# Image loads, a subtracted channel, and one multiply moved to ScalarE in a two-layer MetaFormer kernel

## The chip, the cores and the metric

The kernel runs on one core of one Trainium2 chip. The metric is the device time of one execution in microseconds (us). A core has five engines that run side by side, each with its own instruction stream in program order: PE (TensorE, matrix multiplies), DVE (VectorE), ACT (ScalarE), POOL (GpSimd) and SP (SyncE, which here only issues DMA transfers). They wait for each other through semaphores.

## The reference

The input is x, float32, 4 images of 128 channels and 128 x 128 pixels. Two layers follow, each of a convolution block and a token block, all float32:

```python
x = x + L0_conv(_ln_c(x))        # deformable 3x3 convolution, 128 -> 128 channels
t = _to_tokens(x)                # [4, 16384 tokens, 128]
t = t + L0_ffn(_ln_t(t))         # router softmax, top 2 of 8 experts:
#   sum over the two of p_k * (token @ expert_w[e_k] + expert_b[e_k])
x = _from_tokens(t, x)
x = x + L1_conv(_ln_c(x))        # fft2, a channel mix with alphas and betas, real part of ifft2
t = _to_tokens(x)
t = t + L1_ffn(_ln_t(t))         # 64 experts, each takes its 8 best tokens of an image
x = _from_tokens(t, x)
```

`_ln_c` and `_ln_t` are layer norms over the 128 channels of a pixel: the mean over the channels is taken off and the result is divided by the standard deviation.

## The kernel before

The program runs three large stages one after the other: `phase_a` (the deformable convolution), `phase_bc` (the first token block, and the Fourier block with the gate of the second) and `phase_de` (the experts of the second, and the turn to the output). A group, written G, is 4 image rows, that is 512 pixels. There are NG = 128 groups.

All engines of a stage walk through one list of (step, group) pairs: `order_a` writes it with time slots, `order_b` with the table STEP, in which each step of a group has a lag in rounds. In round s an engine does, in the order of STEP, its part of every step for the group s minus the lag. What stands later in STEP is issued later on the same engine.

`phase_a`. SP loads a group's pixels (L635). PE turns it to pixels x channels (L351), DVE takes its mean and variance (L483, L486), POOL the scale (L554 to L560), ACT writes the normalised pixels (L423) and stores them in DRAM with a border (L432). From there SP loads "windows" of image rows (L655 to L660, 16 DMAs each) into 4 buffers. PE samples a "quad" of output rows from two windows with weights that DVE and POOL build (L528, L568) and DVE transposes (L537). It then multiplies the samples with the 3x3 weights `wcv` (L409), and DVE adds the pixels of the input (L543) and SP stores the sum as `x1d` (L678). The offsets of the convolution need a sum over neighbouring pixels, for which SP shifts tiles (L643, L645, step "shift"). Windows are issued in `order_a` at a quad's slot, in a loop over all that are free; the first four come together at the first quad.

`phase_bc`. The router, expert, Fourier and gate weights are centred over the input channels at the start (L1045 to L1049, L1177 to L1183), so a constant over the channels of a pixel changes no product with them. In a round:

- "read": PE multiplies x1 with `iw`, 128 columns of identity and 8 of router weights, which gives the turned pixels and the logits (L1062). DVE takes statistics (L1196), ACT copies the logits (L1116).
- "scales": POOL makes the three sets of 1/standard deviation of this round, in a chain of eight dependent operations, L1302 to L1318; the last is a power. The chain waits for the statistics and for `pp` of the round before.
- "weights": DVE waits for that scale, then multiplies the logits with it (L1204), finds the two best experts and their weights and ends with `pp` (L1247), which PE turns (L1066), ACT copies and SP writes to DRAM (L1332). Between these small operations stand four "products" of another group (L1173): the weights, spread over 128 partitions by a DMA (L1337), times the pixels x1.
- "experts", "experts2": PE multiplies the products with the expert weights, eight times 512 columns (L1076, L1079), and once more with the expert biases `ebm` (L1081), whose input `pb` has its own DMA (L1345, step "spread_b").
- "mixed": DVE adds x1 (L1254). "turn2": PE turns the sum, ACT copies it (L1133), DVE takes statistics (L1259) and SP stores it.
- "fourier": PE multiplies a mirrored copy with `al`. "x3": DVE multiplies the result with a scale and adds the stored pixels, four times 128 columns (L1268), and takes statistics (L1275). "norm3": ACT scales (L1146). "gate", "best", "sums": PE, ACT and DVE find the best eight tokens of each expert (L1281, L1283).

Of the kernel before, what the change touches and what calls it, by code (L numbers as in the profile page):

```python
# [46 lines left out]
def setup_phase(nc, ctx, ins, k):  # L47
    sem = lambda n: ctx.enter_context(nc.semaphore("s_" + n))
    filled, loaded, w_in, summed, centred = (
        sem(n) for n in ("filled", "loaded", "w_in", "summed", "centred"))  # L50
    T = ctx.enter_context(nc.psum_tensor("s_t", [128, 162], F32))

    with nc.Block() as block:
        @block.vector
        def _(e):
# [7 lines left out]
            e.wait_ge(centred, 1)  # L63
# [7 lines left out]
        @block.sync  # L71
        def _(e):
            e.dma_start(k["wraw"][:, :], ins["wof"][:, :]).then_inc(w_in, 16)
            e.dma_start(k["ident"][:, :], ins["ident"][:, :]).then_inc(loaded, 16)
            e.dma_start(k["wcv"][:, :, :], ins["wcv"][:, :, :]).then_inc(loaded, 16)
            e.dma_start(k["cx"][:, :, :], ins["cx"][:, :, :]).then_inc(loaded, 16)
            e.dma_start(k["cy"][:, :, :], ins["cy"][:, :, :]).then_inc(loaded, 16)
            e.wait_ge(loaded, 64)
            e.wait_ge(w_in, 16)
    retire(nc, (filled, loaded, w_in, summed, centred))  # L80
# [12 lines left out]
NEXT = {"ew": [128, 8, 128], "iw": [128, 136], "ebm": [128, 128], "rb": [128, 8], "al": [128, 128],  # L93
# [66 lines left out]
def order_a():  # L160
# [17 lines left out]
    for s in range(-5, NG + 3):  # L178
# [35 lines left out]
        if 0 <= Z < NG:  # L214
# [6 lines left out]
            put(t0 + 5, "clip", Z)  # L221
        if 0 <= s - 2 < NG:
            for t, slot in enumerate((4, 5, 6, 7, 8, 9, 10, 11, 11)):
                put(t0 + slot, "out", s - 2, t)
            put(t0 + 12, "residual", s - 2)
            put(t0 + 13, "x1_out", s - 2)
    out = []
    windows = 0
    for slot in range(-12, end + 20):
        if slot in samples:  # L230
            Q = samples[slot]
            while windows < B * NHALF and (windows < NWH or last_quad(windows - NWH) < Q):
                out.append(("window", windows))
                windows += 1
            out.append(("sample", Q))
# [7 lines left out]
def phase_a(nc, ctx, ins, k, xtp, offd, x1d):  # L243
# [15 lines left out]
    xo = S("a_xo", [128, 2, 512])  # L259
    P = lambda name, shape: ctx.enter_context(nc.psum_tensor(name, shape, F32))  # L260
# [25 lines left out]

    x_in = [sem(f"x_in{i}") for i in range(NX)]
    tn_out = [sem(f"tn_out{i}") for i in range(NTN)]
# [182 lines left out]
    def vector(e):  # L471
        w = Once(e)
        e.memset(oc[:, :], 0.0)
        e.memset(sx[:, :, :, :], 0.0)
        e.memset(zs[:, :, :, :, :], 0.0)
        e.memset(tt[:, :, 2304:2306], 0.0).then_inc(filled, 1)
        for o in order:
# [61 lines left out]
            elif o[0] == "residual":  # L539
                G = o[1]  # L540
                w.wait_ge(conv_out, G + 1)
                w.wait_ge(x1_out[G % 2], 16 * (G // 2))
                e.tensor_tensor(xo[:, G % 2, :], OB[:, :], xin[:, G % NX, :], ALU.add).then_inc(x1_ready, 1)  # L543

    def gpsimd(e):
        w = Once(e)
        for o in order:
# [13 lines left out]
            elif o[0] == "prod" and o[1] % 2 == 1:  # L561
# [9 lines left out]
                                ALU.mult).then_inc(weighed_pool, 1)  # L571
            elif o[0] == "zsum":
# [55 lines left out]
    def sync(e):  # L628
        w = Once(e)
        for o in order:  # L630
# [6 lines left out]
            elif o[0] == "shift":  # L637
# [4 lines left out]
                for p, n in ((0, 112), (112, 15)):  # L642
# [3 lines left out]
                                ).then_inc(shifted[G % 2], 16)  # L646
            elif o[0] == "window":
# [91 lines left out]
def far_rows(nc, ins, k, xtp, offd, x1d):  # L739


    with ExitStack() as ctx:
# [6 lines left out]
        g = S("f_g", [128, 9, 4, 128]); sT = S("f_sT", [128, 9, 128]); xo = S("f_xo", [128, 128])  # L749
        PT = [ctx.enter_context(nc.psum_tensor(f"f_pt{i}", [128, 512], F32)) for i in range(3)]  # L750
        PO = ctx.enter_context(nc.psum_tensor("f_po", [128, 512], F32))
        started = ctx.enter_context(nc.semaphore("f_started"))
        with nc.Block() as block:
# [6 lines left out]
            def _(e):  # L760
                e.memset(bb[:, :], float(3 * PC + 3))
                e.wait_ge(started, 16)
# [18 lines left out]
        def row(b, y):  # L781
            with nc.Block() as block:
                @block.sync
                def _(e):
                    e.dma_start(orow[:, :], offd[:, bass.ds(b * (H * 18) + y * 18, 18)]).then_inc(off_in, 16)
                    e.dma_start(xr[:, :], ins["x"][bass.ds(b * 128, 128), bass.ds(y * W, W)]).then_inc(x_in, 16)
                    e.wait_ge(added, 1)
                    e.dma_start(x1d[bass.ds(b * 128, 128), bass.ds(y * W, W)], xo[:, :]).then_inc(row_out, 16)
                    e.wait_ge(off_in, 16)
                    e.wait_ge(x_in, 16)  # L790
# [23 lines left out]
                def _(e):  # L814
# [38 lines left out]
                    for t_ in range(9):  # L853
                        e.tensor_scalar(g[:, t_, 0, :], g[:, t_, 0, :], wt[:, 0, t_:t_ + 1], None,
                                        ALU.mult).then_inc(summed, 1)
                        for j in range(1, 4):
# [3 lines left out]
                                                   op0=ALU.mult, op1=ALU.add).then_inc(summed, 1)  # L860
                    e.wait_ge(convolved, 1)
                    e.wait_ge(x_in, 16)
# [40 lines left out]
NX1, NPB, NPT, NPC = 9, 3, 4, 2  # L903
STEP = (("load", -3), ("load2", LAG - 2), ("read", 0), ("turn2", 6), ("fourier", LAG), ("turn3", LAG + 2),
        ("store2", 6), ("turn_p", 2), ("experts", 4), ("p_out", 2), ("scales", 1), ("best", LAG + 3), ("mixed", 5),
        ("stats1", 0), ("stats2", 6), ("x3", LAG), ("store3", LAG), ("spread", 2), ("spread_b", 3), ("norm3", LAG + 1),
        ("gate", LAG + 2), ("experts2", 4), ("place", 5), ("sums", LAG + 3), ("weights", 1), ("turn_scale", 7),
        ("collect", LAG + 4))
NS = NG + LAG
# [29 lines left out]
def order_b():  # L939
    out = [("load", G) for G in range(3)]  # L940
    for s in range(NG + LAG + 5):
# [44 lines left out]
def phase_bc(nc, ctx, ins, k, x1d, x2d, x3d, pd):  # L986

    S = lambda name, shape, dt=F32: ctx.enter_context(nc.sbuf_tensor(name, shape, dt))
    ew, iw, ebm, rb, al, gw, gb, rev = (k[n] for n in ("ew", "iw", "ebm", "rb", "al", "gw", "gb", "rev"))
    x1 = S("b_x1", [128, NX1, 4, 128]); P = S("b_P", [128, NPB, 4, 8, 128]); xf = S("b_xf", [128, NU, 4, 128])  # L990
    st = S("b_st", [128, 2, 12, 6]); ss = S("b_ss", [128, 2, 3, 12]); rs = S("b_rs", [128, 2, 12])
    lr = S("b_lr", [128, 2, 4, 8]); lg = S("b_lg", [128, 2, 4, 8]); mx = S("b_mx", [128, 2, 4, 8])
# [3 lines left out]
    pT = S("b_pT", [128, NPT, 128]); pb = S("b_pb", [128, NPC, 512])  # L996
# [12 lines left out]
    summed_w, centred, collected = (sem(n) for n in ("summed_w", "centred", "collected"))  # L1009
# [4 lines left out]
    lr_ready, nm_ready, exp_ready, x_free, xa_ready, placed, tn3_ready, tnT3_ready, summed = (  # L1014
        sem(n) for n in ("lr_ready", "nm_ready", "exp_ready", "x_free", "xa_ready", "placed", "tn3_ready", "tnT3_ready", "summed"))

    cleared, stats1, stats2, stats3, r_step, lm_ready, w_step, p_ready, z_ready, x2_ready, x3_ready, \
        top_ready, best_ready = (sem(n) for n in (
            "cleared", "stats1", "stats2", "stats3", "r_step", "lm_ready", "w_step", "p_ready", "z_ready",
            "x2_ready", "x3_ready", "top_ready", "best_ready"))  # L1020

    s_step, scaled = sem("s_step"), sem("scaled")
# [4 lines left out]
    pb_in = [sem(f"pb_in{i}") for i in range(NPC)]  # L1027
# [850 lines left out]
```

## Time and profile before

| | |
|---|---|
| time, median of 3 runs | 3831.25 us (3818.33 to 3839.85) |
| the profiled execution | 3841.43 us |
| its span | 3839.4 us |
| PE busy | 3610.1 us (94%) |
| DVE busy | 2961.2 us (77%) |
| ACT busy | 1557.2 us (41%) |
| POOL busy | 1465.1 us (38%) |
| granted PE clock, share of full | 0.953 |

`phase_a` runs from about 7 us to 1955 us of the span, `phase_bc` from about 1962 to 3535, `phase_de` from there to the end. Busy shares over the whole span mix these stages, so each is read by itself. A row of the timeline gives the start of an instruction, its duration, engine, line and tiles; in brackets stands how long the engine had been idle before it and who ended that. DVE rows that follow each other overlap a little, so the time from start to start is what an instruction takes up.

### The profile page before, as it was taken

What the parts mean: (1) busy time and instruction counts of PE and PEld (TensorE: products, weight loads), DVE (VectorE), ACT (ScalarE), POOL (GpSimd) and SP (SyncE); (2) the same over time, 40 slices, a digit from 0 to 9 for tenths busy, and PEclk for the clock granted to TensorE, in tenths of its full rate; (3) what the DMA queues carried; (4) which work ended last, traced back from release to release, by engine and by line L of the source; (5) the groups of instructions that cost most, each with busy time, mean ns of one, the idle gap of its engine ahead of it and who ended that gap; (6) DMA issues with size and microseconds to landing.
All of it is one profiled execution on the core that took longest, in us unless ns stands there. A gap on an engine that the chain in (4) does not pass through costs nothing. (4 is left out here: it accounts for less than half of the span.)

```text
span 3839.4 us, 89557 instructions
## 1 busy us (share of the span) xinstructions
PE 3610.1 (94%) x30999; PEld 2413.2 (63%) x30999; DVE 2961.2 (77%) x9816; ACT 1557.2 (41%) x4565; POOL 1465.1 (38%) x2661
## 2 busy tenths in 40 slices
PE   4999999999999999999969999999999999996668
PEld 3777667777667766777645666666666666664445
DVE  4777767777677676777748999999999999996634
ACT  3444444444444444444302433443443344344234
POOL 3445444454444444545413333333333333333210
PEclk7999999999999999999979999999999999998755
DMA  5545455444554554544437777777777777885789
GB/s 107 113 105 119 106 99 107 107 114 105 103 104 103 118 104 100 107 107 104 76 120 262 275 274 275 270 277 268 269 272 281 274 273 268 286 304 162 264 317 394
DMA packets 651556, 719.00 MB, mean 187 GB/s; under 512 B 102640, under 2 KB 534128, under 8 KB 634720
## 3 DMA queue, kind: packets, MB, share of 16 engines
q1 hardware_dynamic: 545632, 639.30, 55.7%
q10 hardware_dynamic: 104448, 71.85, 6.3%
q8 instruction: 249, 4.08, 0.4%
q14 instruction: 203, 1.66, 0.2%
q0 software_dynamic: 1024, 2.10, 0.2%
HBM read 521.06 MB, written 181.50 MB: 183 GB/s over the span
## 5 line engine op out<-in xcount | busy, mean ns | idle before, releaser
L409 PE MATMUL a_sb<-a_sr,wcv 128*128 128x512 f32 (+3 forms) x2820 | 1053.4, 515 | 1.9 <-issue 1.1
L391 PEld LDWEIGHTS a_sb<-a_tt,a_win 32*128 32x128 f32 x19008 | 643.1, 187 | 151.2 <-issue 151.2
L391 PE MATMUL a_sb<-a_tt,a_win 32*128 32x144 f32 (+1 forms) x19008 | 661.9, 292 | 53.0 <-DMA a_win<-xtp 24.8
L409 PEld LDWEIGHTS a_sb<-a_sr,wcv 128*128 128x128 f32 x2820 | 493.6, 191 | 335.7 <-issue 290.5
L1173 DVE TENSOR_TENSOR b_P<-b_P,b_x 128x1024 f32<-128x1024 f32 x512 | 620.3, 1212 | 0.0
L468 ACT COPY a_sr<-a_sb 128x432 f32<-128x432 f32 (+14 forms) x1172 | 363.0, 389 | 435.9 <-PE a_sb L391 435.9
L496 DVE COPY a_sr<-a_sb 128x432 f32<-128x432 f32 (+14 forms) x1172 | 419.3, 413 | 153.8 <-PE a_sb L391 143.9
L1076 PE MATMUL b_z<-b_P,b_ew 128*128 128x512 f32 x1024 | 461.9, 594 | 0.0
L1079 PE MATMUL b_z<-b_P,b_ew 128*128 128x512 f32 x1024 | 460.3, 592 | 0.0
L1302 POOL TENSOR_TENSOR b_ss<-b_st 128x12 f32<-128x12 f32 (+2 forms) x139 | 30.0, 215 | 1049.8 <-DVE b_pp L1247 963.3
L423 ACT ACTIVATE a_tn<-a_sb,a_rs 128x128 f32<-128x128 f32 x512 | 192.4, 456 | 577.8 <-POOL a_rs L560 577.8
L537 DVE STREAM_TRANSPOSE a_tt<-a_sx 128x576 f32<-128x576 f32 x520 | 401.9, 774 | 16.7 <-POOL a_sx L568 8.0
L543 DVE TENSOR_TENSOR a_xo<-a_sb,a_xin 128x512 f32<-128x512 f32 x128 | 88.6, 692 | 406.0 <-PE a_sb L409 406.0
L568 POOL TENSOR_TENSOR a_sx<-a_hh 128x576 f32<-128x576 f32 x260 | 308.8, 1188 | 24.3 <-DVE a_tt L537 24.3
L1079 PEld LDWEIGHTS b_z<-b_P,b_ew 128*128 128x128 f32 x1024 | 194.6, 190 | 194.1 <-issue 188.0
L1318 POOL TENSOR_TENSOR b_rs<-b_ss,mhalf 128x12 f32<-128x12 f32 (+2 forms) x139 | 302.0, 2172 | 11.0 <-POOL b_ss L1314 0.2
L1076 PEld LDWEIGHTS b_z<-b_P,b_ew 128*128 128x128 f32 x1024 | 188.5, 194 | 184.4 <-issue 184.4
L1146 ACT ACTIVATE c_tn<-c_x,b_rs 128x128 f32<-128x128 f32 x512 | 163.7, 390 | 242.3 <-POOL b_rs L1318 242.2
L450 ACT ACTIVATE a_yr<-a_sb,zero,a_rs 128x162 f32<-128x162 f32 (+2 forms) x594 | 226.4, 467 | 58.7 <-ACT a_tn L423 58.7
L359 PEld LDWEIGHTS a_sb<-wof,a_xin 128*128 128x128 f32 x1024 | 171.7, 196 | 85.0 <-issue 78.4
L615 POOL COPY a_oc<-a_on 128x72 f32<-128x72 f32 x112 | 27.9, 249 | 489.5 <-DVE a_on L508 489.5
L554 POOL TENSOR_SCALAR a_rs<-a_mv 128x4 f32<-128x4 f32 x128 | 71.1, 556 | 355.2 <-DVE a_mv L486 354.8
(186 smaller groups left out, 5284.7 us busy)
## 6 DMA issues: line engine op xcount, KB each, us to landing
b_P<-pd SPq DMA_DIRECT2D x128, 2048.0 KB, 7.6
a_win<-xtp SPq DMA_DIRECT2D x2144, 36.0 KB
a_xin<-in_x SPq DMA_DIRECT2D x128, 256.0 KB, 3.4
xtp<-a_tn ACTq DMA_DIRECT2D x128, 256.0 KB, 5.7
x1d<-a_xo SPq DMA_DIRECT2D x128, 256.0 KB, 4.6
b_x<-x1d SPq DMA_DIRECT2D x128, 256.0 KB, 7.6
x2d<-b_xa SPq DMA_DIRECT2D x128, 256.0 KB, 3.4
pw<-x3d SPq DMA_DIRECT2D x128, 256.0 KB, 6.6
```

What stands on the lines that cost most here:

```text
L391: t = e.matmul(d[:, 0:3 * m_, t0:3, NU_ * i:NU_ * i + nx], win[32 * q:32 * q + 32, half_of(Q, j) % NWH, NWIN // 3 * h + i, :], m, start=(j ...
L409: t = e.matmul(ob[:, r:r + m, :], k["wcv"][:, 3 * (2 - kr) + kx, :], rows[:, :, t_, :], start=(t_ == 0 and r == 0), stop=(t_ == 8))
L423: a = e.activation(tn[:, G % NTN, r, :], TK[:, r, :], ACT.Identity, bias=rs[:, G % 2, r:r + 1], scale=rs[:, G % 2, 4 + r:5 + r])
L450: a = e.activation(yr[:, d:d + 216 * m].rearrange("p (k f) -> p k f", f=216)[:, :, 0:54], YB[r // 2][:, r % 2, 54 * kr:54 * (kr + m)].rear ...
L468: a = e.copy(d, v)
L496: a = e.tensor_copy(d, v)
L537: e.transpose(tt[:, Q % NTP, 0:2304].rearrange("p (j a t x) -> p a t j x", j=2, a=4, t=9)[:, n - quad(Q)[0]], sx[:, n % NST, :, :].rearran ...
L568: e.tensor_tensor(sx[:, n % NST, :, 0:NI * NJ].rearrange("p t (j i) -> p t j i", j=NJ), hh[:, G % 2, i, :, None, 0:NI].to_broadcast([128, ...
L1076: e.matmul(ZE[u][:, :, :], ew[:, x, :], P[:, G % NPB, :, x, :], start=(x == 0), stop=False)
L1079: e.matmul(ZE[u][:, :, :], ew[:, x, :], P[:, G % NPB, :, x, :], start=False, stop=False)
L1173: t = e.tensor_tensor(v, v, x1[:, G % NX1, r, None, :].to_broadcast([128, 8, 128]), ALU.mult)
L1318: e.tensor_tensor(rs[:, u, c], ss[:, u, 2, c], k["mhalf"][:, c], ALU.pow).then_inc(scaled, 1)
```

## The change

- The windows 0 to 3 are issued one by one in the four steps before the first quad, and later ones at most one at a quad's slot and one five slots after it.
- Channel 0 is taken off all other channels. In the setup DVE takes column 0 of `wcv` off the other 127; a new step "load0" loads channel 0 of the input into 127 partitions of `xz`, and POOL subtracts it ("level", 128 x 512). What `phase_a` stores has channel 0 itself and the differences of the others from it.
- In `phase_bc` the identity in `iw` has no row 0, its router row 0 is zero, and a column 136 copies channel 0 to `lr`. Row 0 of x1 is free: POOL multiplies variance (plus the small constant) with 1/standard deviation, `pp` carries the result, and a new DMA writes it to row 0 of x1. Row 0 of the products is then the plain expert weight, and row 0 of `ew` holds the expert bias, so the ninth product, `ebm`, `pb` and "spread_b" go. Before "mixed" POOL sets row 0 of x1 to zero ("clear"). ACT adds channel 0 back while it copies (four times 128 columns).
- "x3" is split: ACT scales (four times 128 columns, from PSUM), and DVE adds once over 512 columns ("x3_sum") a round later. "stats3" and all that follows move one round later.

The diff, cut to its core:

```diff
 setup_phase
-            e.wait_ge(centred, 1)
+            e.wait_ge(wcv_in, 16)
+            e.tensor_tensor(k["wcv"][:, :, 1:128], k["wcv"][:, :, 1:128],
+                            k["wcv"][:, :, 0:1].to_broadcast([128, 9, 127]), ALU.subtract).then_inc(centred, 1)
+            e.wait_ge(centred, 2)
 order_a
+        if 0 <= s - 1 < NG:
+            put(t0 + 6, "load0", s - 1)
         if 0 <= s - 2 < NG:
+            put(t0 + 4, "level", s - 2)
...
+    for h in range(NWH):
+        put(steps[h - 4] + 6, "window", h)
-    windows = 0
+    windows = NWH
     for slot in range(-12, end + 20):
-        if slot in samples:
-            Q = samples[slot]
-            while windows < B * NHALF and (windows < NWH or last_quad(windows - NWH) < Q):
+        for t in (slot, slot - 5):
+            if t in samples and windows < B * NHALF and last_quad(windows - NWH) < samples[t]:
                 out.append(("window", windows))
                 windows += 1
...
 phase_a, gpsimd
+            elif o[0] == "level":
+                G = o[1]
+                w.wait_ge(filled, 1)
+                w.wait_ge(x0_in[G % 2], 32 * (G // 2 + 1))
+                w.wait_ge(convolved, 2 * G + 2)
+                e.tensor_tensor(xin[:, G % NX, :], xin[:, G % NX, :], xz[:, G % 2, :], ALU.subtract
+                                ).then_inc(levelled, 1)
 phase_a, sync
+            elif o[0] == "load0":
...
+                for c, n in ((16, 112), (1, 15)):
+                    e.dma_start(xz[c:c + n, G % 2, :],
+                                ins["x"][b * 128, 4 * q * W:4 * q * W + 512].partition_broadcast(n)
+                                ).then_inc(x0_in[G % 2], 16)
 STEP
+STEP = (("load", -3), ("load2", LAG - 2), ("read", 0), ("clear", 4), ("turn2", 6), ("fourier", LAG), ("turn3", LAG + 3),
+        ("store2", 6), ("turn_p", 2), ("experts", 4), ("p_out", 2), ("scales", 1), ("best", LAG + 4),
+        ("x3_sum", LAG + 1), ("mixed", 5), ("stats1", 0), ("stats2", 6), ("stats3", LAG + 1), ("x3", LAG), ("store3", LAG + 1), ("spread", 2),
+        ("norm3", LAG + 2), ("gate", LAG + 3), ("experts2", 4), ("place", 5), ("sums", LAG + 4), ("weights", 1),
+        ("turn_scale", 7), ("collect", LAG + 5))
 phase_bc, tensor
+        w.wait_ge(weights_ready, 1)
+        w.wait_ge(eb_in, 16)
...
-                w.wait_ge(pb_in[G % NPC], 16 * (G // NPC + 1))
-                e.matmul(ZE[u][:, :, :], ebm[:, :], pb[:, G % NPC, :], start=False, stop=True).then_inc(mixed, 1)
 phase_bc, scalar
-                e.copy(xa[:, G % 3], T2[:, :, :]).then_inc(xa_ready, 1)
+                w.wait_ge(lr_ready, G + 1)
+                for r in range(4):
+                    t = e.activation(xa[:, G % 3, r, :], T2[:, r, :], ACT.Identity, bias=lr[:, G % NLR, r, 8:9])
+                t.then_inc(xa_ready, 1)
+            elif stage == "x3":
...
+                for r in range(4):
+                    t = e.activation(x3t[:, G % 3, r, :], ZC[:, r, :], ACT.Copy, scale=rsr[:, G, 3 - r:4 - r])
+                t.then_inc(x3_scaled, 1)
 phase_bc, vector
             w.wait_ge(P_in[G % NPB], 16 * (G // NPB + 1))
+            w.wait_ge(x1_in[G % NX1], 32 * (G // NX1) + 32)
...
-                    e.tensor_tensor(pp[:, u, 0:64].rearrange("p (a r x) -> p a r x", a=2, r=4),
...
+                    e.tensor_tensor(pp[:, u, 0:32].rearrange("p (r x) -> p r x", r=4), pm[:, u, :, :],
...
-            elif stage == "x3":
...
-                for r in range(4):
-                    t = e.scalar_tensor_tensor(out=x3t[:, G % 3, r, :], in0=ZC[:, r, :],
...
+            elif stage == "x3_sum":
                 w.wait_ge(x2_in[G % 3], 16 * moves(G))
+                w.wait_ge(x3_scaled, G + 1)
+                e.tensor_tensor(x3t[:, G % 3], x3t[:, G % 3], x2r[:, G % 3], ALU.add).then_inc(x3_ready, 1)
 phase_bc, gpsimd
                 e.tensor_tensor(rs[:, u, c], ss[:, u, 2, c], k["mhalf"][:, c], ALU.pow).then_inc(scaled, 1)
+                if G < NG:
+                    w.wait_ge(scaled, G + 1)
+                    w.wait_ge(p_turned, G - 1)
+                    e.tensor_tensor(pp[:, u, 32:36], ss[:, u, 2, 4:8], rs[:, u, 4:8], ALU.mult).then_inc(std_ready, 1)
+            elif stage == "clear":
+                w.wait_ge(z_ready, G + 1)
+                e.memset(x1[0:1, G % NX1], 0.0).then_inc(cleared, 1)
 phase_bc, sync
+        w.wait_ge(centred, 5)
+        e.dma_start(ew[0:1, :, :], ins["eb"][:, :, :]).then_inc(eb_in, 16)
...
+                w.wait_ge(read, G + 1)
+                e.dma_start(x1[0:1, G % NX1], pd[G % NPT * 64 + 32:G % NPT * 64 + 36, :]
+                            ).then_inc(x1_in[G % NX1], 16)
-            elif stage == "spread_b":
...
```

## Rows read from the trace of the kernel before

**Rows 1.** Busy time by stretch (length, PE, PEld, DVE, ACT, POOL, clock, DMA)

```profile
100.00:1780.00 1680.00, 1656.89 (x20744) 1190.84 (x20743) 1183.49 (x3326) 761.06 (x2123) 822.69 (x1340) 0.99 0.50 107
...
2106.00:3464.00 1358.00, 1356.45 (x5632) 826.68 (x5631) 1330.01 (x5182) 547.33 (x1841) 425.19 (x928) 1.00 0.78 276
```

**Rows 2.** Timeline of DVE in one round (start us, us, engine, line, operation, tiles)

```profile
2599.65 1.20 DVE L1173 TENSOR_TENSOR b_P<-b_P,b_x 128x1024 f32<-128x1024 f32 x1
...
2600.95 0.23 DVE L1247 TENSOR_TENSOR b_pp<-b_pm,b_rr 128x64 f32<-128x64 f32 x1
...
2601.96 0.67 DVE L1254 TENSOR_TENSOR b_xn<-b_z,b_x 128x512 f32<-128x512 f32 x1
...
2604.12 1.11 DVE L1268 SCALAR_TENSOR_TENSOR c_x<-b_zc,b_rsr,c_x 128x128 f32<-128x128 f32 x4
...
2606.06 0.17 DVE L1204 TENSOR_TENSOR b_lg<-b_lr,b_rs 128x32 f32<-128x32 f32 x1
```

**Rows 3.** Timeline of PE in the same round: the ninth expert product

```profile
2609.20 1.02 PE L1081 MATMUL b_z<-b_pb,b_ebm 128*128 128x512 f32 x2
```

**Rows 4.** Timeline of POOL: chain's first, third and last operation, and the next first

```profile
2601.43 0.22 POOL L1302 TENSOR_TENSOR b_ss<-b_st 128x12 f32<-128x12 f32 x1 [7.64 <-DVE b_pp L1247]
...
2601.92 0.20 POOL L1306 TENSOR_SCALAR b_ss<-b_ss 128x4 f32<-128x4 f32 x1
...
2603.32 2.27 POOL L1318 TENSOR_TENSOR b_rs<-b_ss,mhalf 128x12 f32<-128x12 f32 x1
2613.22 0.22 POOL L1302 TENSOR_TENSOR b_ss<-b_st 128x12 f32<-128x12 f32 x1 [7.64 <-DVE b_pp L1247]
```

**Rows 5.** Timeline of POOL and DVE in an early round, before "best" begins

```profile
2094.93 0.22 POOL L1302 TENSOR_TENSOR b_ss<-b_st 128x12 f32<-128x12 f32 x1 [7.22 <-DVE b_pp L1247]
...
2099.10 0.19 DVE L1204 TENSOR_TENSOR b_lg<-b_lr,b_rs 128x32 f32<-128x32 f32 x1 [0.32 <-POOL b_rs L1318]
...
2106.29 0.21 POOL L1302 TENSOR_TENSOR b_ss<-b_st 128x12 f32<-128x12 f32 x1 [7.23 <-DVE b_pp L1247]
```

**Rows 6.** Timeline around 1903 us, DVE and POOL in `phase_a`

```profile
1903.19 0.72 DVE L528 TENSOR_TENSOR a_sx<-a_hh 128x576 f32<-128x576 f32 x1
1903.41 1.54 POOL L568 TENSOR_TENSOR a_sx<-a_hh 128x576 f32<-128x576 f32 x1 [3.78 <-DVE a_tt L537]
```

**Rows 7.** All instructions of line L568: ns of one, minimum/median/maximum

```profile
L568 POOL TENSOR_TENSOR a_sx<-a_hh x260: 1169/1177/1694, 33.9 to 1914.3; 128x576 f32<-128x576 f32 x130
```

**Rows 8.** Groups of POOL by shape (busy us, mean ns of one)

```profile
L615 POOL COPY a_oc<-a_on 128x72 f32<-128x72 f32 x112 | 27.9, 249 | 489.5 <-DVE a_on L508 489.5
...
L623 POOL COPY a_oc<-a_on 128x6 f32<-128x6 f32 x16 | 3.0, 188 | 0.0
...
L1865 POOL MEMSET const-float32-0.0<- 128x1 f32 x1 | 0.1, 98 | 0.3 <-issue 0.3
```

**Rows 9.** Timeline of the first 75 us

```profile
41.07 0.78 DVE L537 STREAM_TRANSPOSE a_tt<-a_sx 128x576 f32<-128x576 f32 x1 [1.06 <-POOL a_sx L568]
...
43.38 27.76 SPq L660 DMA_DIRECT2D a_win<-xtp  x64
...
63.35 7.43 PE L391 MATMUL a_sb<-a_tt,a_win 32*128 32x144 f32 x144 [23.70 <-DMA a_win<-xtp]
```

**Rows 10.** Timeline: the first pixels of `phase_bc` on PE

```profile
1971.91 0.38 PE L1062 MATMUL b_rd<-b_iw,b_x 128*128 128x136 f32 x1 [1.98 <-DVE b_gw L1182]
```

**Rows 11.** Timeline: POOL in a step of `phase_a`, ACT and SP in a round

```profile
1791.55 0.56 POOL L554 TENSOR_SCALAR a_rs<-a_mv 128x4 f32<-128x4 f32 x1 [2.63 <-DVE a_mv L486]
...
2605.62 1.28 ACT L1146 ACTIVATE c_tn<-c_x,b_rs 128x128 f32<-128x128 f32 x4 [1.96 <-POOL b_rs L1318]
2605.72 0.45 SPq L1337 DMA_DIRECT2D b_P<-pd  x1
```

**Rows 12.** The page's list of DMA issues: count, KB each, us to landing

```profile
b_P<-pd SPq DMA_DIRECT2D x128, 2048.0 KB, 7.6
...
a_xin<-in_x SPq DMA_DIRECT2D x128, 256.0 KB, 3.4
```

More of the change, by code:

```diff
@@ L48, in setup_phase @@
     sem = lambda n: ctx.enter_context(nc.semaphore("s_" + n))
-    filled, loaded, w_in, summed, centred = (
-        sem(n) for n in ("filled", "loaded", "w_in", "summed", "centred"))
+    filled, loaded, w_in, summed, centred, wcv_in = (
+        sem(n) for n in ("filled", "loaded", "w_in", "summed", "centred", "wcv_in"))
     T = ctx.enter_context(nc.psum_tensor("s_t", [128, 162], F32))
@@ L74, in _ @@
             e.dma_start(k["ident"][:, :], ins["ident"][:, :]).then_inc(loaded, 16)
-            e.dma_start(k["wcv"][:, :, :], ins["wcv"][:, :, :]).then_inc(loaded, 16)
+            e.dma_start(k["wcv"][:, :, :], ins["wcv"][:, :, :]).then_inc(wcv_in, 16)
             e.dma_start(k["cx"][:, :, :], ins["cx"][:, :, :]).then_inc(loaded, 16)
             e.dma_start(k["cy"][:, :, :], ins["cy"][:, :, :]).then_inc(loaded, 16)
-            e.wait_ge(loaded, 64)
+            e.wait_ge(loaded, 48)
             e.wait_ge(w_in, 16)
-    retire(nc, (filled, loaded, w_in, summed, centred))
+            e.wait_ge(wcv_in, 16)
+    retire(nc, (filled, loaded, w_in, summed, centred, wcv_in))
 NCB = H + 2
@@ L92 @@
 REACH = 2.0
-NEXT = {"ew": [128, 8, 128], "iw": [128, 136], "ebm": [128, 128], "rb": [128, 8], "al": [128, 128],
+NEXT = {"ew": [128, 8, 128], "iw": [128, 137], "rb": [128, 8], "al": [128, 128],
         "gw": [128, 2, 128], "gb": [128, 1], "rev": [128, 128]}
@@ L285, in phase_a @@
         sem(n) for n in ("rs_step", "z_step", "oc_ready", "hats_ready", "weighed_pool"))
+    levelled = sem("levelled")
     x_in = [sem(f"x_in{i}") for i in range(NX)]
+    x0_in = [sem(f"x0_in{i}") for i in range(2)]
     tn_out = [sem(f"tn_out{i}") for i in range(NTN)]
@@ L473, in vector @@
         e.memset(oc[:, :], 0.0)
+        e.memset(xz[0:1, :, :], 0.0)
         e.memset(sx[:, :, :, :], 0.0)
@@ L761, in _ @@
                 e.memset(bb[:, :], float(3 * PC + 3))
+                e.memset(xz[0:1, :], 0.0)
                 e.wait_ge(started, 16)
@@ L902 @@
 NU = 10
[L903 to L909, printed above, removed]
+NX1, NPB, NPT, NLR = 9, 3, 4, 8
+STEP = (("load", -3), ("load2", LAG - 2), ("read", 0), ("clear", 4), ("turn2", 6), ("fourier", LAG), ("turn3", LAG + 3),
[3 more added lines that the diff above has]
+        ("turn_scale", 7), ("collect", LAG + 5))
+NS = NG + LAG + 1
 NCH, EC, NW, AHEAD = 8, 8, 8, 3
@@ L940, in order_b @@
     out = [("load", G) for G in range(3)]
-    for s in range(NG + LAG + 5):
+    for s in range(NG + LAG + 6):
         for stage, lag in STEP:
@@ L1061, in tensor @@
                 for r in range(4):
-                    t = e.matmul(RD[:, r // 2, r % 2, 0:136], x1[:, G % NX1, r, :], iw[:, :], start=True, stop=True)
+                    t = e.matmul(RD[:, r // 2, r % 2, 0:137], x1[:, G % NX1, r, :], iw[:, :], start=True, stop=True)
                 t.then_inc(read, 1)
@@ L1115, in scalar @@
                 w.wait_ge(r_step, R_STEPS * (G - 2) + 2)
-                e.copy(lr[:, u].rearrange("p (a b) x -> p a b x", a=2), RD[:, :, :, 128:136]).then_inc(lr_ready, 1)
+                e.copy(lr[:, G % NLR].rearrange("p (a b) x -> p a b x", a=2), RD[:, :, :, 128:137]
+                       ).then_inc(lr_ready, 1)
             elif stage == "weights" and G < NG:
@@ L1146, in scalar @@
                     f = e.activation(tn3[:, u, r, :], x3t[:, G % 3, r, :], ACT.Copy,
-                                     scale=rs[:, (G + LAG) % 2, 8 + r:9 + r])
+                                     scale=rs[:, (G + LAG + 1) % 2, 8 + r:9 + r])
                 f.then_inc(tn3_ready, 1)
@@ L1185, in vector @@
         e.memset(pp[:, :, :], 0.0)
-        e.memset(pb[:, :, :], 0.0).then_inc(cleared, 1)
         e.memset(st[:, :, :, :], 1.0).then_inc(r_step, 1)
@@ L1189, in vector @@
         w.wait_ge(r_step, 1)
+        e.memset(iw[0:1, 128:136], 0.0).then_inc(weights_ready, 1)
         for stage, G in order:
```

98 lines of the change are left out of this document (52 added, 46 removed).

## The prediction

> **What bounds the kernel now.** I read the busy time by stretch first [rows 1]. In `phase_a` PE is busy for 1656.9 of 1680 us, so there only an idle PE can give time back. In the steady part of `phase_bc` (2106 to 3464 us) PE shows 1356 and DVE 1330 of 1358 us; both look full, so the timeline of one round must tell which one the other waits for. One round is 11.79 us, from one start of POOL's chain to the next [rows 4], and 1358 / 11.79 makes 115 such rounds. In it DVE has no wait: `lg` (L1204) has no bracket [rows 2]. PE has the products of eight experts and the biases, and waits for `pp` once per round. DVE is the bound by a little, and the reader should see a third engine close behind: POOL's chain of scales starts 0.25 us after `pp` ends (2600.95 + 0.23 to 2601.43) and ends at 2603.32 + 2.27 = 2605.59, and DVE needs its result at 2606.06 [rows 2, 4]. There are 0.47 us of slack, no more. The early rounds, in which DVE has the "best" step not yet to do, show what happens without slack: DVE waits 0.32 us for POOL, and the round is 2106.29 - 2094.93 = 11.36 us [rows 5]. That is the length of the loop `pp`, chain, `lg`, weights, `pp`. No saving on PE or DVE outside this loop can take a round under it.
>
> **What goes, per round.** PE loses the ninth expert product, 1.02 us [rows 3]: its busy time falls to about 1356 / 115 - 1.02 = 10.8 us, and it is off the path. DVE swaps four multiply-adds, 1.11 us, for one addition over 512 columns, which I price like the other 512-column addition, 0.67; `pp` halves from 0.23 to that of a 32-column operation, 0.17 [rows 2]. DVE then needs 11.79 - 0.44 - 0.06 = 11.29 us. POOL's loop of 11.36 is longer, so it becomes the bound, and of the 0.50 us that DVE saves only 0.43 can be had: 115 x 0.43 = 49 us at most in the steady part.
>
> **What comes, on POOL.** Three new things touch that loop. (1) "clear" stands ahead of the chain in POOL's stream and waits for the last product, whose row ends at 2600.85 [rows 2]; call that e. The chain now starts at e + 0.58 [rows 4]. No row shows a 512-column memset on POOL. A one-column memset is 0.10; copies grow from 188 ns at 6 columns to 249 at 72, 0.92 ns a column, which gives 0.10 + 0.47 = 0.57 us; the two-input operation with 1177 ns for 576 columns gives 1.05 [rows 7, 8]. I take 0.57, as a memset has no more inputs than a copy. With half of the 0.25 us of POOL's start it ends at e + 0.70 and moves the chain by 0.12 (bounds: nothing, and 0.60). What is queued behind it is the chain, and DVE's `lg` waits for that.
> (2) "x3_sum" reads two SBUF tiles and runs right at the start of the chain, where DVE's operations now read at most one and the rest from PSUM. In `phase_a` two two-input operations meet: POOL's L568 starts at 1903.41 while DVE's L528 runs from 1903.19 to 1903.91, and takes 1.54 us in place of its median of 1.18; it was held for 0.36, to about 0.14 before the end of DVE's row [rows 6, 7]. "x3_sum" will stand where L1254 starts now, e + 1.11, and last 0.67, to e + 1.78 [rows 2]. The third operation of the chain, now at e + 1.07, moves to e + 1.19 by (1) and cannot go before e + 1.64: 0.45 us more (bounds 0 and 0.5; the near row is this one, so 0.45).
> The Trainium skill (SBUF — State Buffer, section "Who interferes with whom") states this as a rule that speaks against the change: a VectorE instruction with two SBUF inputs contends with a GpSimd instruction that reads SBUF, and the later one stands still until the first is through. The trace agrees (0.36 us); by that rule the sum is mine, without it the first rival's.
> (3) POOL multiplies `pp[32:36]` after the power, a small operation that may meet `lg` or the first product: 0 to 0.2 us a round; I take 0, since it is not ahead of `lg`.
> The round is then 11.36 + 0.12 + 0.45 = 11.93 us, 0.14 longer than now: 115 x 0.14 = **+16 us**.
>
> **What costs nothing, and its cover.** ACT gets two times four operations of 128 columns; four such are 1.28 us [rows 11], so 2.56 a round less the old copy of about 0.6, on an engine busy for 547 of 1358 us [rows 1], which waits 1.96 us for POOL before them [rows 11]. If that cover went, "norm3" and the exponential that DVE waits for would be late. On SP, "load2" now waits for "x3_sum" of the same round, about 1.5 us after `pp`, and behind it are the store, the write of `pp`, the spread of the weights and the new DMA into row 0, each 0.45 to issue [rows 11]. The spread goes out at 2605.72 and lands 7.6 us later, at 2613.3 [rows 11, 12]; its first product is at 2606.1 + 11.8 = 2617.9 [rows 2]. Of this cover of 4.6 us some 2.9 may go (1.5 + 3 x 0.45). Beyond that every us is a us of each round. "spread_b" and its 0.4 us of issue go. In `phase_a` "level" is about 1.05 us by L568's rate [rows 7], beside the 2.63 us for which POOL waits before L554 in each step [rows 11]; the two loads of channel 0 are 0.9 us on SP, and only "level" waits for them, one step later. The later windows move by five slots at image borders only.
>
> **The ends of the stages.** In the first quad PE stands idle for 23.7 us until the windows come, at 63.35, though the last weights for it are turned at 41.85; all 64 window DMAs are issued in one go from 43.38, 27.76 us [rows 9]. Issued earlier, they let PE start at 41.85 at best, 21.5 us sooner. But 32 of them, 13.9 us of SP, now go ahead of the shifts that these weights come from; if all of that delays them, 7.6 us are left. I take the middle, **-14.5 us**. The subtraction on `wcv` is at most 1.3 us (1143 columns at the 1.20 us per 1024 of a product [rows 2]), partly beside the setup's loads: +0.5. At the start of `phase_bc` SP waits for the centred weights, issues the biases and only then the pixels, and PE's first product waits for those: now at 1971.91, right behind the centring [rows 10]; then 0.45 of issue [rows 11] and the 3.4 us of a 256 KB load [rows 12] later: +3.9. The pipeline is one round deeper; in the last rounds, which have no products, a round is little more than the chain's 4.2 us, less the 1.02 us of `ebm` in some three rounds before: +2 (0 to 5). Together -8 us.
>
> **The sum.** +16 - 8 = +8 us. The profiled execution took 3841.4 us, 3839.4 of span and 2.0 around it, so 3849 on its scale. It was 10 us over the median of the three runs, so on the median's scale the forecast is 3831 + 8 = 3839 us.
>
> **Rivals.** *Faster: "x3_sum" does not hold the chain.* Against it is the held L568; for it, that POOL's operations here are 0.2 us short, and may slip in between. The round is 11.36 + 0.12 = 11.48, 0.31 shorter: -36 - 8 = -44, 3787 us. With a free "clear" too, 11.33, the floor: -61, 3770 us. *Slower: "clear" is as dear as a two-input operation.* It then ends at e + 1.18, the chain cannot start before "x3_sum" is through at e + 1.64, and is 1.06 later: 12.42 a round, +72 - 8, 3895 us. Against it: a memset reads nothing. From 0.43 us of clear and hold together a round is longer than now. *The spread comes late.* If the SP queue loses more than its cover, by 1 us, rounds grow by about that: some 3950 us. Rows 11 and 12 speak against it.
>
> **How the numbers follow.** The forecast has 0.44; with the bounds of the first term and of the start it holds 3820 to 3862. The faster rival has 0.36, since the hold rests on longer operations of another stage; the slow "clear" 0.15; the late spread 0.05. A measurement of this kernel tells about 0.5%, 19 us, from no change. Faster by more: 0.36. Of the forecast 0.32 is within it and 0.12 above 3850, with the last two 0.32 slower. The range leaves out the last two and reaches to the first rival with part of its floor: 3778 to 3875.
>
> **What would show it.** In the changed trace: `lg` with a bracket that names POOL's power in every round; a chain operation near its start of about 0.6 us in place of 0.2; a memset row of 0.57; no L1081; PE idle before `pp` is turned by about 1 us; the first quad at about 49 us. A round near 11.4, chain operations all at 0.2 us, or a bracket that names a DMA before the products would prove the forecast wrong.

## The result and the profile after

The changed kernel takes **3802.45 us** (median of 6, 3796.0 to 3808.31), the kernel before 3830.86 (median of 6); the ratio is 0.9932, with a 95% interval of 0.9917 to 0.9947. It is 26 us faster by the ratio and 28 by the medians. The forecast was 3839, 8 us slower. The range, 3778 to 3875, holds the time; the sign is wrong.

Busy time by stretch, columns as in [rows 1]:

```profile
100.00:1780.00 1680.00, 1671.57 (x21029) 1199.58 (x21022) 1202.49 (x3365) 772.89 (x2154) 1034.23 (x1474) 1.00 0.52 126
2106.00:3430.00 1324.00, 1242.60 (x5326) 772.58 (x5325) 1258.96 (x4752) 741.97 (x2615) 534.27 (x1140) 1.00 0.77 278
```

In the steady part of `phase_bc` neither PE (1243 of 1324) nor DVE (1259) is full any more, so both wait for something. The timeline of one round tells for what; DVE, POOL and one line of PE:

```profile
2507.87 1.20 DVE L1226 TENSOR_TENSOR b_P<-b_P,b_x 128x1024 f32<-128x1024 f32 x1
...
2509.12 0.51 POOL L1372 MEMSET b_x<- 1x512 f32 x1 [6.41 <-DVE b_P L1226]
2509.17 0.19 DVE L1300 TENSOR_TENSOR b_pp<-b_pm,b_rr 128x32 f32<-128x32 f32 x1
...
2509.61 0.21 POOL L1349 TENSOR_TENSOR b_ss<-b_st 128x12 f32<-128x12 f32 x1
...
2510.08 0.20 POOL L1353 TENSOR_SCALAR b_ss<-b_ss 128x4 f32<-128x4 f32 x1
2510.15 0.67 DVE L1317 TENSOR_TENSOR c_x<-c_x 128x512 f32<-128x512 f32 x1
2510.34 0.53 POOL L1355 TENSOR_SCALAR b_ss<-b_ss 128x8 f32<-128x8 f32 x1
...
2511.82 2.27 POOL L1365 TENSOR_TENSOR b_rs<-b_ss,mhalf 128x12 f32<-128x12 f32 x1
...
2514.12 0.19 DVE L1257 TENSOR_TENSOR b_lg<-b_lr,b_rs 128x32 f32<-128x32 f32 x1 [0.36 <-POOL b_rs L1365]
...
2521.11 0.30 PE L1106 MATMUL b_x<-ident,b_pp 128*128 128x128 f32 x1 [0.69 <-issue]
...
2521.26 0.21 POOL L1349 TENSOR_TENSOR b_ss<-b_st 128x12 f32<-128x12 f32 x1
```

`lg` now has the bracket that the prediction named: DVE waits 0.36 us for POOL's power in every round, and PE is idle 0.69 us before it turns `pp`. POOL's loop is the bound. One operation of the chain, L1355, takes 0.53 us where the others take 0.2, and it runs beside "x3_sum" (L1317, 2510.15 to 2510.82). But the round is 2521.26 - 2509.61 = **11.65 us**, 0.14 less than the 11.79 of [rows 4], and not 0.14 more. L1355 is held like this in 112 of the 115 steady rounds.

The ends of the stages, PE's first quad and its first pixels in `phase_bc`, and the wait in front of each (compare [rows 9, 10]):

```profile
48.29 3.26 PE L403 MATMUL a_sb<-a_tt,a_win 32*128 32x144 f32 x48 [4.46 <-DVE a_tt L550]
...
1944.30 2.16 PE L1101 MATMUL b_rd<-b_iw,b_x 128*128 128x137 f32 x8 [5.08 <-DMA b_x<-x1d]
```

The first quad comes 15 us sooner, at 48.29 (63.35 before). The last "residual" of `phase_a` (DVE's addition of the input's pixels, once per group; a step is the time from one to the next) starts at 1923.98 where the profile of before has 1953.80: 30 us, twice the forecast. The start of `phase_bc` gives back 2.8 us (POOL's first chain is 27.0 us earlier, no longer 29.8).

### The profile page after: what moved, and what is told of

Read it like the earlier page. It is cut to its first block and busy times, and to the rows that moved or that the text cites. A ratio compares the mean times of both kernels' runs of the same rounds, so it can differ in the third digit from the quotient of the medians.

```text
span 3801.1 us, 90975 instructions
## 1 busy us (share of the span) xinstructions
PE 3507.7 (92%) x30743; PEld 2369.3 (62%) x30743; DVE 2906.9 (76%) x9434; ACT 1781.2 (47%) x5461; POOL 1812.1 (48%) x3052
## 5 line engine op out<-in xcount | busy, mean ns | idle before, releaser
L1372 POOL MEMSET b_x<- 1x512 f32 x128 | 65.9, 515 | 815.2 <-DVE b_P L1226 815.2
L550 DVE STREAM_TRANSPOSE a_tt<-a_sx 128x576 f32<-128x576 f32 x520 | 401.7, 773 | 16.8 <-POOL a_sx L582 8.1
L582 POOL TENSOR_TENSOR a_sx<-a_hh 128x576 f32<-128x576 f32 x260 | 308.8, 1188 | 14.6 <-DVE a_tt L550 14.6
L591 POOL TENSOR_TENSOR a_xin<-a_xin,a_xz 128x512 f32<-128x512 f32 x128 | 223.8, 1749 | 28.0 <-DMA a_xz<-in_x 27.9
L1175 ACT ACTIVATE b_xa<-b_t,b_lr 128x128 f32<-128x128 f32 x512 | 145.9, 368 | 166.3 <-PE b_t L1125 166.3
L371 PEld LDWEIGHTS a_sb<-wof,a_xin 128*128 128x128 f32 x1024 | 171.4, 196 | 83.2 <-issue 76.5
```

The lines of the kernel that those rows point to most:

```text
L550: e.transpose(tt[:, Q % NTP, 0:2304].rearrange("p (j a t x) -> p a t j x", j=2, a=4, t=9)[:, n - quad(Q)[0]], sx[:, n % NST, :, :].rearran ...
L582: e.tensor_tensor(sx[:, n % NST, :, 0:NI * NJ].rearrange("p t (j i) -> p t j i", j=NJ), hh[:, G % 2, i, :, None, 0:NI].to_broadcast([128, ...
L591: e.tensor_tensor(xin[:, G % NX, :], xin[:, G % NX, :], xz[:, G % 2, :], ALU.subtract).then_inc(levelled, 1)
```

## Experiments

The profile of before was itself 10 us above its median, so the 30 us of `phase_a` needed a test first. The first theory was that the image borders give them: the old order issues 32 window DMAs in one go there, and the residual's steps 31, 63 and 95 are 22.5, 21.1 and 22.3 us long (most are 14.3; the steps just ahead of these three, 30, 62 and 94, are 19.9 to 21.1); the new order spreads the windows.

**Windows alone**, before with the new `order_a`:

```
+    for h in range(NWH):
+        put(steps[h - 4] + 6, "window", h)
...
-            while windows < B * NHALF and (windows < NWH or last_quad(windows - NWH) < Q):
...
+        for t in (slot, slot - 5):
+            if t in samples and windows < B * NHALF and last_quad(windows - NWH) < samples[t]:
...
```

> The kernel before with the new order of the windows and nothing else. Theory (the image borders): the changed trace reaches the last residual 29.8 us earlier, 8.5 at the start and about 7 at each of the three image borders, where the old order issued 32 window DMAs in one go; so this kernel alone should be about 30 us faster, some 3801, with steps 31, 63 and 95 of the residual at 14 to 16 us in place of 21 to 22.5, and the rounds of phase_bc stay at 11.79. Rival (the prediction's sizing): only the start gains, 14.5 us, so 3816, and the long steps at the borders stay; their end in the changed trace then came from the channel-0 loads and the subtraction or from chance.

Measured: ratio 0.9962 (0.9948 to 0.9976), 14.5 us of 3828. The rounds stay at 11.79. Steps 31, 63 and 95 are 14.3 us now, as the theory said, and at most 14.6 in all nine profiles with the new order. Steps 30, 62 and 94 are 19.9 to 24.1 us in every profile, with either order; here 62 is 23.07. But the time is 14.5 us better, not 30: the theory has the steps right and their worth wrong, because it took that from one profile of before. The prediction's 14.5 us stand.

**First windows alone**, before with only the first two of the lines above and the old `while`:

> The kernel before with only the first four windows issued earlier; the other windows keep the old rule (all that are free at a quad's slot, in one go). Theory: the start alone is worth the 8.5 us that the first residual of the changed trace is early, so about 3822, and the steps of 21 to 22.5 us at the three image borders are still there. Rival (prediction): 14.5 us, 3816.

Measured: 0.9964 (0.9952 to 0.9977), 13.8 us by the ratio, 10.5 by the medians of the ten runs, and border steps of 19.6, 20.7 and 14.9. So the start carries most of it. Between the two kernels stand 3.2 us by the means of ten runs each, and the scatter of these runs leaves anything from nothing to 7 us for the spreading at the borders.

**Changed kernel, old windows**, the same edit backwards:

> The changed kernel with the old order of the windows; all else of the change is in. Theory: what is left is phase_bc's part: 115 rounds of 11.65 in place of 11.79 (-15 to -16 us), +3 at its start and up to +7 at its end, together -5 us: about 3826, not to be told from no change, and the long steps at the image borders are back. Rival (the prediction's price of the rounds, +16 us, being hidden by chance): 3850 or more.

Measured: 0.9962 (0.9945 to 0.998), 14.5 us: `phase_bc` alone is worth as much as the windows. The expectation of 5 us was too low, because it took the last 7 us from one profile (below). And the old order, with its burst of 32, shows no long steps at 31 and 63 here (95 is 16.1, and 62 is 23.7) and ends at 1935.83. Why a burst sometimes stalls and sometimes not can be read on SP and DVE. Before, around the first border:

```profile
526.83 12.58 SPq L660 DMA_DIRECT2D a_win<-xtp  x32
539.51 0.58 SPq L643 DMA_DIRECT2D a_zs<-a_zz  x1
...
549.50 0.23 DVE L505 TENSOR_TENSOR a_on<-a_zs,a_zz 128x72 f32<-128x72 f32 x1 [5.58 <-DMA a_zs<-a_zz]
```

and the same place in this experiment:

```profile
527.46 12.33 SPq L687 DMA_DIRECT2D a_win<-xtp  x32
539.90 0.57 SPq L662 DMA_DIRECT2D a_zs<-a_zz  x1
...
546.29 0.19 DVE L516 TENSOR_TENSOR a_on<-a_zs,a_zz 128x72 f32<-128x72 f32 x1
```

In both the shifts are issued 12 us late, behind the 32 windows. In the first they land so late that DVE waits 5.58 us, with the evictions that PE needs queued behind that wait; in the second they are there in time. The landings in the two traces say the same: the last two DMAs of the shift are issued at 540.77 and 541.66 and land at 548.45 and 549.48 before, but are issued at 541.16 and 542.05 and land at 543.82 and 544.19 here. So the burst takes the slack away, and the landing decides. Why they land late in one run and not in the other stays open.

**Without the ninth product**, before without L1081 (the biases of the experts are left out), which is also another profile of the old `phase_a`:

```
-                e.matmul(ZE[u], ebm, pb[:, G % NPC, :], start=False, stop=True).then_inc(mixed, 1)
```

> The kernel before without the ninth product on PE, the one of weights and biases (the computation leaves the biases of the experts out); the rest, phase_a too, is that of before. Theory: VectorE bounds the round, so the 1.02 us of PE bring nothing, 11.79 stays. Rival: PE, which showed 1356 of 1358 us busy, was the bound, and the round falls to the 11.36 of POOL's loop. In passing it gives a second profile of the old phase_a: if the 22 us steps at the image borders differ from those of the kernel before, their length is scatter of the execution.

Measured: the round stays at 11.79 (11.783 over 115 rounds). `lg` has no bracket, and PE now stands idle before it turns `pp`:

```profile
2607.81 0.30 PE L1066 MATMUL b_x<-ident,b_pp 128*128 128x128 f32 x1 [0.84 <-DVE b_pp L1247]
```

A PE that showed 1356 of 1358 us busy was not the bound. The last residual is at 1936.84, with steps 31, 63 and 95 of 15.2, 16.2 and 20.9, 17 us sooner than in the profile of before and with the same code in `phase_a`: that profile was an unlucky one.

Now the round. **Without clear** (row 0 is not cleared, and the residual addition does not wait for it):

```
-                w.wait_ge(cleared, G + 1)
...
-                e.memset(x1[0:1, G % NX1], 0.0).then_inc(cleared, 1)
```

> The changed kernel without the clearing of row 0 of the pixels on POOL, and without the wait for it before the residual addition (the computation leaves that clearing out). Theory: the memset runs from 0.05 to 0.56 us after the last product, while the chain cannot start before 0.25 us after the end of pp, which is 0.54 after the last product: it costs nothing, the round stays at 11.65. Rival (prediction): it costs 0.12 us a round, the round becomes 11.53.

```profile
2503.47 0.19 DVE L1300 TENSOR_TENSOR b_pp<-b_pm,b_rr 128x32 f32<-128x32 f32 x1
...
2503.91 0.21 POOL L1348 TENSOR_TENSOR b_ss<-b_st 128x12 f32<-128x12 f32 x1 [6.90 <-DVE b_pp L1300]
...
2504.44 0.68 DVE L1316 TENSOR_TENSOR c_x<-c_x 128x512 f32<-128x512 f32 x1
2504.66 0.53 POOL L1354 TENSOR_SCALAR b_ss<-b_ss 128x8 f32<-128x8 f32 x1
```

Measured: 11.67, no gain. The chain starts 0.25 us after `pp` ends, with or without the memset, and the held operation is still there. "clear" is free.

**The sum from PSUM**: same place, length and output, but one input is the Fourier tile in PSUM (unscaled and of the next group, so the values are others); three waits keep the tile in order:

```
-                e.tensor_tensor(x3t[:, G % 3], x3t[:, G % 3], x2r[:, G % 3], ALU.add)
+                e.tensor_tensor(x3t[:, G % 3], ZC[:, :, :], x2r[:, G % 3], ALU.add)
```

> The changed kernel, in which x3_sum reads the Fourier products in PSUM, unscaled and of the next group, in place of the scaled tile in SBUF (the computation uses the wrong products there). It stands at the same place, has the same length of 512 columns and writes the same tile; only one of its two inputs is in SBUF now. Theory (two SBUF inputs hold POOL): the fourth operation of the chain falls from 0.53 to 0.2 us and the round from 11.65 to 11.33, where POOL's loop and VectorE's own 11.3 us meet. Rival (the operation is held by something else, as the write, or by VectorE's mere activity): 0.53 and 11.65 stay.

```profile
2508.37 0.20 POOL L1356 TENSOR_SCALAR b_ss<-b_ss 128x4 f32<-128x4 f32 x1
2508.43 0.67 DVE L1320 TENSOR_TENSOR c_x<-b_zc,c_x 128x512 f32<-128x512 f32 x1
2508.63 0.20 POOL L1358 TENSOR_SCALAR b_ss<-b_ss 128x8 f32<-128x8 f32 x1
...
2512.07 0.19 DVE L1259 TENSOR_TENSOR b_lg<-b_lr,b_rs 128x32 f32<-128x32 f32 x1
```

Measured: 0.20 us for the operation that took 0.53, no bracket at `lg`, a median round of 11.32 and one run of 3768.67. The second SBUF input is the cause of the hold.

**The sum at the start**, `("x3_sum", LAG + 1)` moved ahead of `("best", LAG + 4)` in `STEP`:

> The changed kernel with x3_sum ahead of the best step, so that it starts 0.24 us after the last product, before POOL's chain, and ends at 0.91. Theory (an operation of POOL that starts while x3_sum runs is held to about 0.15 us before its end): the first operation of the chain, otherwise at 0.54, is held to 0.76, 0.22 us; the round is 11.32 + 0.22 = 11.54. Rival (the hold is a fixed price of some 0.33 us, wherever the operations meet): 11.65. Second rival (two operations of the chain are held, since this one covers the time of two): 11.7 or more.

```profile
2504.93 0.68 DVE L1317 TENSOR_TENSOR c_x<-c_x 128x512 f32<-128x512 f32 x1
2505.25 0.43 POOL L1349 TENSOR_TENSOR b_ss<-b_st 128x12 f32<-128x12 f32 x1
```

Measured: 11.54, as expected from the rule. The held operation would have ended at 2505.46; it ends at 2505.68, so its work began 0.14 us before the end of DVE's row (2505.61). What a hold costs depends on where the operations meet: 0.22 here, 0.33 in the changed kernel.

**The sum during the power**, `x3_sum` moved behind `stats2` in `STEP`:

> The changed kernel with x3_sum after the statistics of x2, so that it starts while POOL's power of 2.27 us runs. Theory (the later of the two stands still until the earlier is through): x3_sum waits for the end of the power or is stretched to it, and 0.67 us of sum and 0.85 of statistics then lie between the power and lg: the round grows by 1.0 to 1.5 us, to about 12.9. Rival (only POOL's reading of its inputs at the start counts): no operation of the chain is held, x3_sum takes 0.67, and the round is 11.3 to 11.4.

```profile
2507.33 2.27 POOL L1365 TENSOR_TENSOR b_rs<-b_ss,mhalf 128x12 f32<-128x12 f32 x1
...
2508.15 0.68 DVE L1317 TENSOR_TENSOR c_x<-c_x 128x512 f32<-128x512 f32 x1
...
2509.65 0.18 DVE L1257 TENSOR_TENSOR b_lg<-b_lr,b_rs 128x32 f32<-128x32 f32 x1
```

Measured: a median round of 11.32, one run of 3775.95: the theory falls here, and the rival holds. "x3_sum" runs its 0.68 us in the middle of a power of 2.27 us, and neither is longer for it; 109 rounds are like this. In three rounds, ahead of and behind the steady ones, the two start together, and there the power is held:

```profile
2074.53 2.84 POOL L1365 TENSOR_TENSOR b_rs<-b_ss,mhalf 128x12 f32<-128x12 f32 x1
2074.57 0.68 DVE L1317 TENSOR_TENSOR c_x<-c_x 128x512 f32<-128x512 f32 x1
```

The power takes 2.84 in place of 2.27 us, so its work began 0.14 us before the end of the sum, as that of the short operations does. What counts is where the two start. The mean round is 11.40, because in 11 rounds the products now wait for the spread, as here:

```profile
2283.21 1.23 DVE L1226 TENSOR_TENSOR b_P<-b_P,b_x 128x1024 f32<-128x1024 f32 x1 [1.60 <-DMA b_P<-pd]
```

**Scaling in PSUM**, the whole computation: ScalarE scales the Fourier tile in place, early in the round, and "x3_sum" reads it in the same round, behind the statistics of x1; the lags of `stats3` and what follows go back by one:

```
-                    t = e.activation(x3t[:, G % 3, r, :], ZC[:, r, :], ACT.Copy, scale=rsr[:, G, 3 - r:4 - r])
+                    t = e.activation(ZC[:, r, :], ZC[:, r, :], ACT.Copy, scale=rsr[:, G, 3 - r:4 - r])
...
-                e.tensor_tensor(x3t[:, G % 3], x3t[:, G % 3], x2r[:, G % 3], ALU.add)
+                e.tensor_tensor(x3t[:, G % 3], ZC[:, :, :], x2r[:, G % 3], ALU.add)
```

> The whole computation, as a better version: ScalarE scales the Fourier products in place in PSUM, early in the round, and x3_sum reads them from there in the same round, after the statistics of x1; so it has one SBUF input, and the pipeline is one round shallower again. Theory: no operation of the chain is held, the round is about 11.33, 115 x 0.32 = 37 us less than the changed kernel, and the end of the stage is some us shorter: 3760 to 3768. Rival (VectorE or the scaling on ScalarE is the next bound, since the scaling now has to end before x3_sum): the round stays at 11.5 to 11.7, 3785 to 3803.

Measured: a round of 11.32 (11.329 over 115), 3768.13 us, ratio to before 0.985 (0.9832 to 0.9868). DVE shows 1237 of 1264 us busy. **Loads first** adds to it that SP issues the first three pixel loads of `phase_bc` ahead of the bias load:

> The better version (the scaling in place in PSUM) in which SP issues the first three pixel loads of phase_bc ahead of the wait for the centred weights and the bias load, not behind them. Theory: in the changed kernel PE's first product waited 5.1 us for these pixels; it now waits only for the biases, some 2 to 3 us sooner, and the rounds stay at 11.32: 3764 to 3767, not to be told from the better version. Rival: the bias load lands as late as the pixels did, no gain.

Measured: 3768.28, ratio 0.9841 (0.9817 to 0.9866), from which no gain can be read: PE's first wait falls from 5.21 to 3.68 us and is now for the biases. Both beat the changed kernel by about 1%.

**Fourier on VectorE**, the four multiply-adds back on DVE and the pipeline one round shallower again, the ninth product still away:

> The changed kernel with the scaling of the Fourier tiles and their addition back on VectorE as four operations of 128 columns, as before the change, in the same round; the ninth product stays away, clear and the other parts stay. Theory: VectorE is the bound again with 11.79 - 0.06 (the shorter pp) = 11.73 us a round: so taking the ninth product away is worth nearly nothing, and the scaling on ScalarE is worth only 0.08 us of the 0.44 that it takes off VectorE, since the held chain eats the rest. Rival (the prediction's sum): without x3_sum the loop with clear is 11.48, and VectorE fits into it: 11.5.

```profile
2501.43 1.11 DVE L1314 SCALAR_TENSOR_TENSOR c_x<-b_zc,b_rsr,c_x 128x128 f32<-128x128 f32 x4
...
2503.36 0.18 DVE L1250 TENSOR_TENSOR b_lg<-b_lr,b_rs 128x32 f32<-128x32 f32 x1
```

Measured: 11.756 over 115 rounds, `lg` without a bracket: DVE is the bound. Of the 0.44 us that the addition on 512 columns can take off the round (11.76 to 11.32), the held chain takes 0.33 back.

The readings side by side: last residual of `phase_a` and mean round over 115 rounds, from one profile each, and the time with the number of runs (us; the kernel before took 3825.62 to 3830.86 beside the other sets of runs). Runs of one kernel differ by 12 us and more (3796.0 to 3808.31 for the changed one), so where there is one run the round is what counts.

```
before                  1953.80   11.786   3830.86  (6)
without the ninth       1936.84   11.783   3823.05  (1)
first windows alone     1935.89   11.787   3817.59 (10)
windows alone           1932.77   11.787   3813.34 (10)
changed, old windows    1935.83   11.661   3812.99  (7)
changed                 1923.98   11.658   3802.45  (6)
without clear           1927.92   11.675   3812.43  (1)
Fourier on VectorE      1918.93   11.756   3804.03  (1)
sum at the start        1922.83   11.548   3783.13  (1)
sum in the power        1929.04   11.400   3775.95  (1)
sum from PSUM           1922.97   11.345   3768.67  (1)
scaling in PSUM         1922.41   11.329   3768.13  (4)
loads first             1921.55   11.329   3768.28  (4)
```

## Why the prediction was wrong

**The bound was read rightly.** DVE first, POOL's loop of 11.36 us close behind, PE not at all: the run without the ninth product shows 11.79 unchanged, and with DVE relieved `lg` waits for POOL in each round. That PE waits for `pp` once per round could not be read from the rows of before, where it hardly ever stands idle there; it shows only without the ninth product.

**The step that failed is the term of the round**, the prices of "clear" and of the hold added up to +16 us; it measured 115 x (11.658 - 11.786) = -15. The range holds the time only because it reaches over to the first rival. The mechanism, a chain held by "x3_sum", is there, and its rule too (work begins 0.14 us before the end of DVE's row, taken from [rows 6], holds to 0.01). Its size, 0.57 us in all over 11.36, came out as 0.29, for three reasons that sum up to the 0.28 us of 11.93 - 11.65:
- "clear" was priced at 0.12 and is 0. The estimate of 0.57 us for the memset was near (0.51). But half of POOL's start was put in front of it, and it begins 0.05 us after the product, not 0.12; so it ends at 0.56, when the chain, which has to wait for `pp` and 0.25 us more, cannot start before 0.54 anyway. It runs in the time in which POOL would stand.
- The hold was 0.45 and is 0.33, and this follows from the first: with the 0.12 of "clear" the chain's third operation would have come 0.08 us after the start of "x3_sum" and been held; without it, it starts at 2510.08, 0.07 us ahead, and the fourth is held, which was due 0.26 us later. A price that hangs on which of two operations comes first should have been worked out for both orders.
- The shorter `pp` (0.23 to 0.19) was taken off DVE's sum and not off POOL's loop, though `pp` stands in that loop too: 0.04.

**The first rival** (no hold, 11.48) was wrong in its mechanism, and nearer in its time: it gave 3787, the forecast 3839, and the kernel takes 3802. Its floor of 11.33, which its own terms do not give (11.36 with nothing added), is what the runs without a hold reach. That "clear" is as dear as a two-input operation is refuted by its 0.51. The late spread did not come: DVE's products wait 1.3 us for it in the whole run. With the sum in the power it begins to show, 6.5 us in 11 rounds. Without it and without a hold, DVE is the next limit: 1237 of 1264 us busy at 11.33.

**The ends.** -14.5 for the windows is what the times show (-14.5 and -13.8, each with some 5 us of interval to either side), though the first residual is only 8.5 us early in the changed trace; where the rest is won stays open. That they meet is in part luck: the term was the middle between 21.5 and 7.6, with no row for a place between them. It did not come as described either: SP issued 48 of the 64 window DMAs ahead of the first quad, and PE waited for the last weights, whose shifts stand behind windows on SP: they were turned at 48.14 (L550, 47.36 + 0.78), not at 41.85. The sentence that later windows move "at image borders only" passed over a burst of 32 DMAs with the DMAs of a shift behind it; the runs leave 0 to 7 us for its worth. The setup cost more (the first pixels reach PE at 11.49 in place of 9.54, and at 10.6 or later in every trace with the new setup: 1 to 2 us, not 0.5), the start of `phase_bc` less (2.8, not 3.9). The end of `phase_bc`, from chain 128 to the next phase, took 84.6 us after 77.2, but 77.6 in the same code with the old windows; the mean granted clock of these stretches was 0.76, 0.88 and 0.89. So the deeper pipeline costs some 0.4 us there in the pair at nearly the same clock. It is not what the 7 us need: the scaling in PSUM is not deeper than before and takes 83.0 us there at 0.78. They seem to go with the clock, which no run set; the run without the ninth product, 76.5 us at 0.81, does not fit.

With the measured round the prediction's own sum is -15 - 8 = -23 us, against -26 (-20 to -32 by the interval). The scatter of `phase_a` hid this at first sight: read from the two profiles alone, the windows would have been worth 30 us and `phase_bc` almost nothing.

"level" in `phase_a` was put at 1.05 us; it takes 1.27 at least, 1.82 in the median, as L541 on DVE reads two SBUF tiles as well and holds it the same way (start 1207.73, held to 0.14 before 1208.44, plus 1.27 is 1209.57, its end):

```profile
1207.69 0.75 DVE L541 TENSOR_TENSOR a_sx<-a_hh 128x576 f32<-128x576 f32 x1
1207.73 1.84 POOL L591 TENSOR_TENSOR a_xin<-a_xin,a_xz 128x512 f32<-128x512 f32 x1
```

Nothing waits for it: the steps stay at 14.29 us.

## What to carry to other kernels

When work is taken off the bounding engine, write down the next loop operation by operation, each with its start relative to one event, and put the new operations in: 0.1 us decides which operation a hold catches, and a new operation that runs while its engine waits anyway costs nothing. Move an addition with two SBUF inputs away from a chain of short POOL operations, or let it read one input from PSUM: that was worth some 31 us here (0.9932 to 0.985, with a pipeline one round shallower), more than the change itself. Do not size a stage from one profile each if its steps vary from run to run: undo that part alone and time it.

## What was not expected of the hardware

A power on POOL over 12 columns takes 2.27 us, and a DVE addition with two SBUF inputs that starts 0.82 us into it is neither held nor holds it (0.68 and 2.27 us), while POOL operations of 0.2 us that start under such an addition stand until 0.14 us before its end. So POOL is not closed to DVE for as long as its row lasts. Where the sum starts 0.03 to 0.04 us after the power's row, the power is held, 2.83 to 2.84 us; 0.05 us after it (power at 2086.42, sum at 2086.47) the power has its 2.27 us and the sum takes 0.71; from 0.09 us on neither is longer. The two meet only at the start of the power's row. That it is the power's reading that is over by then is an inference. The Trainium skill (SBUF — State Buffer, section "Who interferes with whom") states the rule of the two SBUF inputs and calls the shared ports an exclusive lock. The run with the sum from PSUM agrees with the rule (0.53 to 0.20 us); the power differs from a lock over the whole instruction, and there the measurement decides.

The landing of small DMAs behind a burst of 32 varies from run to run: the last of a shift, issued at 541.66 and 542.05 us, landed 7.8 us later in one trace and 2.1 us later in the other, 5.6 us late for DVE and in time.
